# Local scores in three column groups, one edge product per batch, folds by transposition, gates turned in one go

**Trace summary.** How to read it: one execution, slowest core, us unless ns; L and a number is a source line. 1 busy time by engine, 2 the same in 40 slices (tenths; PEclk the granted TensorE clock), 3 DMA queues, 4 the chain that set the end, 5 groups by cost and what they waited for, 6 DMA issues and landing times.

```text
span 214.0 us, 3483 instructions
## 1 busy us (share of the span) xinstructions
PE 194.3 (91%) x1155; PEld 110.4 (52%) x1155; DVE 124.8 (58%) x385; ACT 122.8 (57%) x240; POOL 63.3 (30%) x84
## 2 busy tenths in 40 slices
PE   6998998799979999999998799997999999999961
PEld 6544494488554647474664365434434543444321
DVE  4597877756765428664739747756932383323440
ACT  0586682535766774757573873856535595464610
POOL 3000003041199003420241143276250323323540
PEclk9999999999999999999999999999669999999995
DMA  4234165000000000000000058076000590195101
GB/s 122 53 71 82 18 178 100 3 0 2 0 3 0 0 3 2 2 0 3 0 0 2 5 124 170 2 171 124 0 0 0 123 210 1 42 198 94 36 0 36
DMA packets 16899, 10.58 MB, mean 49 GB/s; under 512 B 11188, under 2 KB 16500, under 8 KB 16882
## 3 DMA queue, kind: packets, MB, share of 16 engines
q1 hardware_dynamic: 16402, 10.34, 22.6%
q10 hardware_dynamic: 480, 0.03, 0.2%
HBM read 9.51 MB, written 0.86 MB: 48 GB/s over the span
## 4 chain that ended last, share of the span: by engine, by line
PE 76%; DVE 9%; ACT 4%; issue 3%; POOL 2%; DMA 2%; ACTq 1%; POOLq 0%; DVEq 0%
PE ps L1326 14%; PE ps L1334 10%; PE ps L1218 8%; PE ps L1245 7%; PE ps L1230 7%; PE ps L1050 5%; PE ps L1342 3%; PE ps L1102 3%; PE ps L1161 3%; PE ps L1257 2%; PE ps L1282 2%; PE ps L1105 2%; DMA tokb<-in_L_tok_b 2%; PE ps L1006 2%; PE ps L1274 2%
## 5 line engine op out<-in xcount | busy, mean ns | idle before, releaser
L996 ACT ACTIVATE ts<-ps,b1s 128x378 f32<-128x378 f32 x64 | 33.4, 576 | 29.1 <-PE ps L1326 29.0
L1326 PE MATMUL ps<-nS,w1s 64*128 64x378 f32 x128 | 37.0, 535 | 0.0
L676 DVE CUSTOM_DVE_ANT_0 ts<-ps,hankel 126x742 f32<-126x742 f32 x24 | 22.3, 930 | 24.4 <-PE ps L1218 24.4
L940 ACT ACTIVATE xT<-ts,nmax 126x742 f32<-126x742 f32 x24 | 21.8, 910 | 13.6 <-DVE nmax L676 13.5
L1334 PE MATMUL ps<-ts,w2s 128*64 128x378 f32 x128 | 25.6, 517 | 1.5 <-DVE ts L811 1.2
L948 ACT ACTIVATE pT<-ps 126x378 f32<-126x378 f32 x48 | 20.5, 479 | 3.2 <-PE ps L1230 3.0
L1230 PE MATMUL ps<-ident,xT 126*126 126x126 f32 x144 | 20.2, 277 | 2.3 <-ACT pT L948 2.3
L1326 PEld LDWEIGHTS ps<-nS,w1s 64*128 64x128 f32 x128 | 14.5, 191 | 14.4 <-ACT ts L996 5.9
L1218 PE MATMUL ps<-kS,qk 64*126 64x372 f32 x96 | 21.7, 523 | 0.0
L1230 PEld LDWEIGHTS ps<-ident,xT 126*126 126x126 f32 x144 | 15.5, 142 | 11.1 <-issue 6.4
L375 POOL TENSOR_TENSOR ln<-ln,half_neg 126x6 f32<-126x6 f32 (+1 forms) x3 | 5.5, 1845 | 49.2 <-DVE ln L572 49.2
(11 more groups left out here) (170 smaller groups left out, 315.9 us busy)
## 6 DMA issues: line engine op xcount, KB each, us to landing
gb<-gate_rows SPq DMA_DIRECT2D x8, 378.0 KB, 6.1
qk<-gate_rows SPq DMA_DIRECT2D x8, 378.0 KB, 6.9
xT<-in_x_columns SPq DMA_DIRECT2D x2, 375.0 KB, 3.7
hankel<-table_ext SPq DMA_DIRECT2D x1, 675.3 KB
xr<-in_x SPq DMA_DIRECT2D x4, 157.5 KB
out<-h SPq DMA_DIRECT2D x4, 157.5 KB
w1s<-in_L_ffn_W SPq DMA_DIRECT2D x2, 256.0 KB
w2s<-in_L_ffn_W SPq DMA_DIRECT2D x1, 256.0 KB
```

The costliest lines, as they stand in the source:

```text
L676: nc.vector.tensor_tensor_reduce(out=sc[:, i % 2, :].rearrange("p (h m) -> p h m", h=2), in0=s, in1=bias, scale=-1.0, scalar=BIG, op0=ALU. ...
L940: nc.scalar.activation(pr[:, i % 2, 0:NW], sc[:, i % 2, :], ACT.Exp, bias=nmax[:, i % 2:i % 2 + 1], scale=-1.0, accum_out=rsum[:, i:i + 1] ...
L996: nc.scalar.activation(ge[:, k % RG, :], ps[:, k % 4, 0:HALF], ACT.Gelu, bias=b1s[:, k % E:k % E + 1]).then_inc(gelu_done, 1)
L1326: mm(ps[:, k % 4, 0:HALF], w1s[rows, e, :], nS[rows, b, HALF * hf:HALF * hf + HALF], start=True, stop=True).then_inc(up_mm, 1)
```

**Timings so far.**

- time, median of 3 runs (lowest, highest): 216.8 us (214.24, 218.44)
- time of the profiled execution: 215.77 us
- its span: 214.0 us
- mean granted TensorE clock: 0.974
- busy: PE, DVE, ACT, POOL: 91%, 58%, 57%, 30%
- chain that ended last: PE, DVE, ACT, issue: 76%, 9%, 4%, 3%
- L1050 `window_scores` on the chain: 4.7%
- L1342 `y_rows` on the chain: 3.3%

**Computes.**

```python
WIN = 9
# 1. windowed additive attention (n_w = 742)
score  = einsum('nwsu,u->nws', tanh(qry[:, :, None, :] + key + b), v)   # 9 scores per row
weight = softmax(score, axis=2)
h      = einsum('nwsc,nws->nwc', x_win, weight)
# 2. attention over the 742 rows, with a relative bias, then two layernorms
h = h + layernorm(softmax(q @ k.T + rel_bias) * scale @ v @ proj_w + proj_b) * ln2_g + ln2_b
# 3. eight experts, each row weighted by its two largest gate probabilities
for w1, bb1, w2, bb2, we in experts:
    acc = acc + we[:, None] * (gelu(xf @ w1 + bb1) @ w2 + bb2)
h = h + acc
```

**Modification.**

`window_scores` uses three column groups of 32 and 252 columns each; tanh goes position by position from the start. The edge product takes all five tiles at once: the edge weights of a batch are transposed together, and multiplied with `xE`, a block matrix that GpSimd builds from eight new small loads (`x_next`). The loads of `bvc`, `wproj`, `scalec` and `projb` are issued after those loads; `bvc` and `wproj` count for `attw_in`. `values_rows` and `y_rows` transpose all 128 columns against the identity, where they multiplied with a folding matrix, and VectorE adds the two halves. The gates of a batch are transposed once, 48 rows in one go, and written with one transfer. The order of VectorE's adds around the first softmax is moved, and the warming matmuls are spread out.

```diff
-        v9 = sb("v9", [128, WIN, C])
+        v9 = sb("v9", [128, WIN, VW])
...
-        aw = sb("aw", [P, 2 * NT, GROUPS_T * WIN])
+        aw = sb("aw", [P, 2 * NT, P])
         awT = sb("awT", [P, 2, NT, P])
-        awE = sb("awE", [P, 2, NT - 1, P])
+        awE = sb("awE", [P, 2, P])
+        aw_next = sb("aw_next", [P, 2, NT * WIN])
+        x_next = sb("x_next", [NX, B, C])
+        xE = sb("xE", [P, B, NT, C])
+        own = sb("own", [NX, 2, NT // 2])
...
-        PE_POST = by_slot((15.5, 16, 16.5, 19.5, 20.5), (21, 21.5, 22.5) + x(3, 5), x(7, 9, 11, 18, 20), x(22, 24, 27, 34, 36))
-
-        ACT_POST = by_slot((16, 16, 18, 20, 21), (21, 22, 23) + x(4, 6), x(8, 10, 13, 19, 21), x(23, 25, 29, 35, 37))
+        PE_POST = by_slot((15.5, 16, 16.5, 19.5), (21, 21.5, 22.5) + x(3), x(7, 9, 11, 18), x(22, 24, 27, 34))
+
+        ACT_POST = by_slot((16, 16, 18, 20), (21, 22, 23) + x(4), x(8, 10, 13, 19), x(23, 25, 29, 35))
...
-            sp.dma_start(bvc[:, :], col(qkv_b[2 * C:3 * C])).then_inc(attw_in, 16)
-            sp.dma_start(wproj[:, :], proj_w).then_inc(attw_in, 16)
-            sp.dma_start(scalec[:, :], bass.AP(scale.tensor, 0, [[0, 128], [1, 1]])).then_inc(foldw_in, 16)
-            sp.dma_start(projb[:, 0, :], bass.AP(proj_b.tensor, 0, [[0, P], [1, C]])).then_inc(foldw_in, 16)
...
+            for b in range(B):
+                for first, row, n in ((1, 0, 3), (2, 3, 2)):
+                    sp.dma_start(x_next[WIN * row:WIN * (row + n), b, :],
+                                 bass.AP(xrow.tensor, (b * L + first * P) * C, [[PAIR * C, n], [C, WIN], [1, C]])
+                                 ).then_inc(xnext_in, 16)
+            sp.dma_start(bvc[:, :], col(qkv_b[2 * C:3 * C])).then_inc(attw_in, 16)
+            sp.dma_start(wproj[:, :], proj_w).then_inc(attw_in, 16)
+            sp.dma_start(scalec[:, :], bass.AP(scale.tensor, 0, [[0, 128], [1, 1]])).then_inc(foldw_in, 16)
+            sp.dma_start(projb[:, 0, :], bass.AP(proj_b.tensor, 0, [[0, P], [1, C]])).then_inc(foldw_in, 16)
...
             def gates(b):
-                for h in range(2):
-                    sp.wait_ge(cw_h, 2 * b + h + 1)
-                    sp.dma_start(bass.AP(gate_rows, b * E * NP + HALF * h, [[NP, E], [1, HALF]]),
-                                 frow[LO * h:LO * h + E, :]).then_inc(gate_out[h], 16)
+                sp.wait_ge(cw_h, b + 1)
+                sp.dma_start(bass.AP(gate_rows, b * E * NP, [[P, E * NT], [1, P]]),
+                             frow[0:E * NT, 0:P]).then_inc(gate_out, 16)
                 if b == 1:
                     sp.wait_ge(s_mm, 2 * NT)
                 if b >= 2:
                     sp.wait_ge(yg_done, E * (b - 1))
+                sp.wait_ge(gate_out, 16 * (b + 1))
                 for h in range(2):
-                    sp.wait_ge(gate_out[h], 16 * (b + 1))
                     for hf in range(2):
...
+            nc.gpsimd.memset(xE[:, :, :, :], 0.0).then_inc(mask_step, 1)
+            nc.gpsimd.memset(own[:, :, :], 1.0).then_inc(mask_step, 1)
+            pool.wait_ge(mask_step, 5)
+            for odd in range(2):
+                row0 = odd * WIN * (NT // 2)
+                t = own[:, odd, :]
+                nc.gpsimd.affine_select(out=t, in_=t, compare_op=ALU.is_ge, fill=0.0, base=-row0,
+                                        pattern=[[-WIN, NT // 2]], channel_multiplier=1).then_inc(mask_step, 1)
+                pool.wait_ge(mask_step, 6 + 2 * odd)
+                nc.gpsimd.affine_select(out=t, in_=t, compare_op=ALU.is_ge, fill=0.0, base=row0 + WIN - 1,
+                                        pattern=[[WIN, NT // 2]], channel_multiplier=-1).then_inc(mask_step, 1)
+                pool.wait_ge(mask_step, 7 + 2 * odd)
+            pool.wait_ge(xnext_in, 2 * B * 16)
+            for b in range(B):
+                nc.gpsimd.tensor_tensor(xE[0:NX, b, :, :].rearrange("p (m k) c -> p m k c", k=2),
+                                        x_next[:, b, :].unsqueeze(1).unsqueeze(2).to_broadcast([NX, NT // 2, 2, C]),
+                                        own[:, :, :].rearrange("p k m -> p m k").unsqueeze(3)
+                                        .to_broadcast([NX, NT // 2, 2, C]), ALU.mult).then_inc(xE_set, 1)
...
+                e = es[:, j, :, :].rearrange("p (u b) r -> p b u r", b=2)[:, h, :, :]
+                groups = P // WIN
                 nc.vector.tensor_tensor(
                     aw[:, :, :].rearrange("p (u b) (g r) -> p b u g r", b=2, r=WIN)[:, h, :, :, :],
-                    es[:, j, :, :].rearrange("p (u b) r -> p b u r", b=2)[:, h, :, :].unsqueeze(2)
-                    .to_broadcast([P, NT, GROUPS_T, WIN]),
-                    band[:, :, :].unsqueeze(1).to_broadcast([P, NT, GROUPS_T, WIN]), ALU.mult).then_inc(aw_done, 1)
+                    e.unsqueeze(2).to_broadcast([P, NT, groups, WIN]),
+                    band[:, 0:groups, :].unsqueeze(1).to_broadcast([P, NT, groups, WIN]), ALU.mult)
+                nc.vector.tensor_tensor(
+                    aw_next[EDGE:P, h, :].rearrange("p (u r) -> p u r", r=WIN), e[EDGE:P],
+                    band[EDGE:P, groups, :].unsqueeze(1).to_broadcast([NE, NT, WIN]), ALU.mult).then_inc(aw_done, 1)
...
             add_chunk(3)
-            add_chunk(4, 0)
             window_softmax(0)
-            add_chunk(4, 1)
             window_weights(0)
             window_sums(0)
             window_weights(1)
             nc.vector.memset(pr[:, :, NW:NP], 0.0).then_inc(edge_set, 1)
-            add_chunk(4, 2)
-            add_chunk(5, 0, 1)
+            add_chunk(4)
             first_rows(0)
             first_moments(0, 1)
-            add_chunk(5, 2)
+            add_chunk(5, 0)
             weights()
             first_normalize()
+            add_chunk(5, 1, 2)
             weights_out()
...
-                nc.vector.tensor_copy(ob[:, b % 2, tiles, :],
-                                      ps[0:P, 6, 0:GT * C].rearrange("p (i c) -> p i c", c=C)).then_inc(o_read, 1)
+                o = ps[0:P, 6, 0:GT * 128].rearrange("p (i s c) -> p i c s", s=2, c=C)
+                nc.vector.tensor_reduce(ob[:, b % 2, tiles, :], o, AX.X, ALU.add).then_inc(o_read, 1)
...
-                y = ps[0:P, 6, 0:3 * C].rearrange("p (t c) -> p t c", c=C)
-                nc.vector.tensor_tensor(yo[:, b, tiles, :], y, h1[:, b, tiles, :], ALU.add).then_inc(y_sum, 1)
+                y = ps[0:P, 6, 0:3 * 128].rearrange("p (t s c) -> p s t c", s=2, c=C)
+                nc.vector.tensor_tensor(yo[:, b, tiles, :], y[:, 0, :, :], h1[:, b, tiles, :], ALU.add).then_inc(y_even, 1)
+                dve.wait_ge(y_even, n + 1)
+                nc.vector.tensor_tensor(yo[:, b, tiles, :], y[:, 1, :, :], yo[:, b, tiles, :], ALU.add).then_inc(y_sum, 1)
...
             def tanhs(k, lo=0, hi=RC):
-                for r0, r1 in ((0, RC),) if k < WHOLE else ((r, r + 1) for r in range(lo, hi)):
-                    act.wait_ge(sum_dve, RC * k + r1)
-                    t = ts[:, k % TS, r0:r1, :]
+                for r in range(lo, hi):
+                    act.wait_ge(sum_dve, RC * k + r + 1)
+                    t = ts[:, k % TS, r, :]
...
-                nc.scalar.activation(frow[:, :], ps[:, 2 * j, 0:HALF], ACT.Copy).then_inc(f_copied, 1)
+                nc.scalar.activation(frow[0:3 * VW, 0:PAIR], ps[0:3 * VW, 2 * j, 0:PAIR], ACT.Copy).then_inc(f_copied, 1)
...
-                nc.scalar.activation(awE[0:TAIL, n, 0:4, EDGE:P], ps[0:TAIL, t, HALF:HALF + 4 * NE]
-                                     .rearrange("p (i n) -> p i n", n=NE), ACT.Copy)
-                nc.scalar.activation(awE[0:TAIL, n, 4, EDGE:P], ps[0:TAIL, t + 1, HALF:HALF + NE],
-                                     ACT.Copy).then_inc(awT_ev, 1)
+                nc.scalar.activation(awE[0:NX, n, EDGE:P], ps[0:NX, t, HALF:HALF + NE], ACT.Copy).then_inc(awT_ev, 1)
...
-            tanhs(3, 0, 2)
+            tanhs(3, 0, 1)
             window_exp(0)
-            tanhs(3, 2, 3)
+            tanhs(3, 1, 3)
...
-                if part in (3, 4):
-                    h = part - 3
-                    act.wait_ge(cwT_mm, 2 * b + h + 1)
-                    at_least(act, gate_out[h], 16 * b)
-                    nc.scalar.activation(frow[LO * h:LO * h + E, :], ps[0:E, 7, 0:HALF], ACT.Copy).then_inc(cw_h, 1)
+                if part == 3:
+                    act.wait_ge(cwT_mm, b + 1)
+                    at_least(act, gate_out, 16 * b)
+                    nc.scalar.activation(frow[0:E * NT, 0:P], ps[0:E * NT, 7, 0:P], ACT.Copy).then_inc(cw_h, 1)
...
-                    if r == 0 or k >= WHOLE:
-                        pe.wait_ge(tanh_w, tanhs_until(k, r))
-                    for h in range(2):
-                        c0 = HALF * h + TAIL - res
-                        ins = mm(ps[C * h:C * h + C, 2 * j, 0:HALF], v9[:, res, :], ts[:, k % TS, r, c0:c0 + HALF],
+                    pe.wait_ge(tanh_w, tanhs_until(k, r))
+                    for g in range(3):
```

(88 more changed lines are left out.)

**Effect.** New time over old: 1.066, so slower.

The changed kernel takes 229.5 us (median of 4 runs, 228.74 to 229.78), the kernel before 215.65 us beside it (214.24 to 218.44): slower, at a ratio of 1.066 (95% interval 1.0568 to 1.0752). The span of the profiled execution grew from 214.0 to 227.7 us, and the mean granted TensorE clock fell from 0.974 to 0.908.

What follows compares the result with a forecast made beforehand. TensorE, 91% busy, was taken to bound the kernel. From 216.8 us, plus 9 for the late first stage, plus 1 for clock, minus 1.5 and 7 of savings, gave about 218 us, range 209 to 224.

Steps and rivals of the forecast that it cites:

- The wait for the weight loads: Before the second chunk of scores: wproj issued near 21.5 us, landing at 24 to 26, TensorE idle some 8 us.
- The loss at the end of that stage: End of the first softmax's stage: softmax about 7.5 us later, about 9 us lost with the adds moved behind the first normalisation.
- Clock: TensorE idle while waiting for wproj may also cost clock, perhaps 1 us.
- The savings behind the first stage: Behind the first local stage: about 7 us off the path, and 1.5 us from edge products of batches 2 and 3.
- The savings alone give about 207 us: Case for the whole kernel: if the new loads land early, only the savings count, giving about 207 us.
- The sizes of the products: On TensorE: score chunk pair two thirds of 4.03 us; four edge products 0.5 us each; gates save 3.6, folds 2.3.

**Why the prediction was wrong.**

The forecast was 218 us, within 2% of the kernel before; it is 229.5 us. The forecast had the main mechanism right, TensorE standing still for a weight load issued late, and two terms of its sum wrong: the loss in the windowed stage, with what the clock adds to it (10 us forecast, 17.5 measured), and the savings behind that stage (8.5 us forecast, about 3.5 measured). The main cause of the loss is the order of the loads: two small weight loads were put behind the bias table and eight new loads, and TensorE, which works in order, stood still for them. The kernel before with nothing but that order of loads took 228.32 us, a ratio of 1.0604, and every later place of its trace moved by 12.3 to 12.7 us. The changed kernel with only those loads put back took 217.69 us.

- **The wait for the weight loads: right, and sized too small.** The forecast had wproj issued near 21.5 us, landed at 24 to 26, and TensorE idle for some 8 us. It was issued at 22.78, landed at 26.6, and the idle was 11.16 us, from 15.5 us on. The eight new loads took 0.72 us each to issue (5.78 us together), where the row of a similar load had suggested 0.5. The transfer took 3.8 us from issue to landing, where it took 2.1 us when it was issued ahead of the table. The Trainium skill, in "DMA: Bandwidth & Descriptors", section "Queues, rings and completion order", says that a DMA engine consumes the descriptors of a ring in their order. The 3.8 against 2.1 us agree with it; no run here separates how much of that is waiting behind earlier transfers.

- **The loss at the end of that stage: mis-sized, 9 us forecast, 17.5 us measured** (the first attention scores start at 59.0 us, 41.5 before). It has two parts that add up, and the clock of the next point is inside them. The load order alone, in the old arithmetic, gives 12.6, where the forecast had 7.5 and 1 for the clock. The new order of VectorE's adds gives most of the rest: with all loads early the scores start at 46.5 us, 5.0 late, and with the adds put back as well they start at 42.1, so the adds cost 4.4 us. The forecast gave them 1.5. They stand around the first normalisation, so the last chunk reaches TensorE in pieces with 1.50 and 2.41 us of idle between, and the key and query products behind it ran at half clock, 2.89 us in place of 1.54 (2.13 with the adds put back).

- **Clock: the direction right, about 1 us forecast, about 2.6 us measured.** In the wait the granted clock went from 1.00 to 0.50, that is from 2.4 to 1.2 GHz, and the next chunk took 2.74 us in place of 1.48. With sixteen more warming products through the wait the clock stayed at 1.00, and the kernel took 226.09 us, 3.4 us less, of which 0.77 us is an earlier start of the weight products. The Trainium skill says in "TensorE: Matmul & The Clock Gate", section "Part 1: The HAM clock gate", that "the default state is throttled, and activity releases the throttle"; the clock that falls when TensorE idles and stays when it is fed agrees.

- **The savings behind the first stage: 8.5 us forecast (7 and 1.5), about 3.5 us measured.** This is a step of the forecast that failed: it summed busy time removed from TensorE as if all of it came off the path. In the last stage 3.9 us came off: the way from the first `up` to the last `y_rows` fell from 76.3 to 72.4 us. In the attention nothing did: that stretch took 91.4 us before and 91.8 after, although edge products, folds and gate transpositions had shrunk. Up to the gates of the first batch it had gained 1.5 us (73.0 against 74.5). There TensorE waits for VectorE's gate product (2.40 us before, 2.75 after), and behind the wait the granted clock is now 0.51 for 6 us, so that eight products take 2.79 us where they took 1.49. From there to the first `up` it lost 1.8 us (18.8 against 17.0). With the transposition of those gates one tile later it took 17.2 us from there to the first `up`, in one trace.

- **"The savings alone give about 207 us": refuted for the change as it stands.** With all twelve loads early the kernel took 216.05 us, level with the kernel before (ratio 1.0045, 0.9999 to 1.0091). With the adds put back too it took 212.69 us, against 215.66 to 218.39 for the kernel before on that chip (ratio 0.9799, 0.971 to 0.9888). The arithmetic of the change pays by 1 to 3%; the order of loads and adds that came with it cost more. With those gates also transposed one tile later, one of four runs took 207.06 us, at a granted clock of 0.995; the other three took 211.73 to 214.62, so the forecast's 207 is not shown to be within reach.

- **The sizes of the products: close.** A chunk of scores takes 1.48 us at full clock in three column groups, against 2.02 (half of 4.03) in two: 0.73 in place of the two thirds forecast. The output folds fell from 7.4 to 4.8 us in all, 2.6 against 2.3 forecast, and the gate transpositions by 3.0 against 3.6. The wide edge products take 3.0 us in all, where the forecast had four of 0.5 us. These are sums of busy times, not of time on the path.

**What to carry to other kernels.**

A small load has a place in its queue, and moving it behind others moves every engine that waits for it in order: here the place of two small loads behind a table and eight loads of a few kilobytes cost about 12 us, more than all that the arithmetic saved. Before summing what a change takes from the busiest engine, look stage by stage at which engine the waits end with: here 1.5 us won on TensorE in front of a wait for VectorE were lost behind it, most of them to half clock. When a new order of loads or adds comes along with new arithmetic, measure it alone in the old kernel.

**What the runs showed of the hardware.**

Issuing a load costs time on its queue that does not follow its size: the eight new ones, of 4.5 and 6.8 KB, took 0.63 to 0.78 us each on the sync queue, while the four large loads of x's rows, 157.5 KB each, took 0.39 to 0.62 us each.

GpSimd's and VectorE's multiplies took longer where they overlapped. In the changed kernel GpSimd builds the edge blocks while VectorE idles, four multiplies in 3.21 us, and VectorE's multiply of 30x54 elements takes 0.21 us:

```profile
26.25 3.21 POOL L392 TENSOR_TENSOR xE<-x_next,own 45x384 f32<-45x384 f32 x4 [20.72 <-DMA x_next<-in_x]
...
36.36 0.21 DVE L567 TENSOR_TENSOR aw_next<-es,band 30x54 f32<-30x54 f32 x1
```

With all loads early the same multiplies meet VectorE's, and take 4.63 and 0.75 us; VectorE's next multiply of that shape, at 25.79 us and after GpSimd's end, takes 0.21 us again:

```profile
19.53 4.63 POOL L392 TENSOR_TENSOR xE<-x_next,own 45x384 f32<-45x384 f32 x4 [14.00 <-DMA x_next<-in_x]
...
23.48 0.75 DVE L567 TENSOR_TENSOR aw_next<-es,band 30x54 f32<-30x54 f32 x1
```

The Trainium skill names this in "GPSIMD Engine Reference", section "Specifications": the two engines share their interfaces to SBUF, with contention where VectorE's instruction has two inputs in SBUF. Here that instruction has two such inputs, and took 3.6 times as long.
